# Attention scores in four 32-row tiles of the TensorE array, straight from the keys, in a two-layer graph transformer on eight cores

**Profiler page.** The page is one execution under the profiler, slowest core; times in us unless marked ns, Lnnn a source line. Parts: engine busy times, 40 slices in busy tenths (PEclk is TensorE's granted clock), DMA queues, the critical chain, the costliest instruction groups (busy, mean ns, idle before and its releaser), DMA issues.

```text
span 299.5 us, 5797 instructions; the slowest of 8 cores (296.3 to 299.5 us)
## 1 busy us (share of the span) xinstructions
PE 280.8 (94%) x1846; PEld 247.0 (82%) x1846; DVE 194.4 (65%) x624; ACT 165.3 (55%) x490; POOL 155.1 (52%) x181
## 2 busy tenths in 40 slices
PE   5996979999899999999999989999999999999990
PEld 4885958888688779998889978888899988789990
DVE  2567746767989777774568766236866558534664
ACT  3555655779896957666658667639810227650000
POOL 7000335545888655664386996963992164201431
PEclk9997998999999999999999999999999999999998
DMA  6999774462540226430533440221501110100001
GB/s 145 237 196 251 159 98 95 98 191 56 144 124 0 55 62 154 145 115 24 113 90 112 128 99 0 80 83 53 159 0 55 53 53 1 55 0 0 28 27 53
DMA packets 31038, 26.87 MB, mean 90 GB/s; under 512 B 5152, under 2 KB 30240, under 8 KB 31008
## 3 DMA queue, kind: packets, MB, share of 16 engines
q1 hardware_dynamic: 31008, 26.50, 35.2%
HBM read 17.05 MB, written 3.15 MB: 67 GB/s over the span
## 4 chain that ended last, share of the span: by engine, by line
PE 83%; DMA 4%; DVE 4%; POOL 2%; issue 2%; SPq 2%; ACT 1%; POOLq 0%; ACTq 0%
PE bank L602 17%; PE bank L582 17%; PE bank L475 11%; PE bank L507 10%; PE bank L551 8%; PE bank L472 8%; PE bank L521 4%; PE bank L535 3%; DMA gT<-gT 3%; PE bank L488 2%; SPq L371 2%; DMA stage<-in_L_gnn_Wk_dram 1%; ACT pT L711 1%; PE bank L541 1%; PE bank L460 1%
## 5 line engine op out<-in xcount | busy, mean ns | idle before, releaser
L699 ACT ACTIVATE probs<-scores,neg_max 128x128 f32<-128x128 f32 x160 | 62.2, 396 | 20.8 <-DVE neg_max L891 19.5
L1100 POOL TENSOR_TENSOR probs<-probs,weight 128x512 f32<-128x512 f32 x40 | 40.6, 1040 | 52.4 <-DVE weight L912 49.8
L582 PE MATMUL bank<-xT,w_slot 128*128 128x512 f32 x216 | 51.4, 393 | 0.1
L582 PEld LDWEIGHTS bank<-xT,w_slot 128*128 128x128 f32 x216 | 40.0, 188 | 9.1 <-issue 1.1
L507 PE MATMUL bank<-gT 128*128 128x512 f32 (+2 forms) x168 | 36.4, 365 | 3.0 <-DMA gT<-gT 3.0
L891 DVE CUSTOM_DVE_ANT_0 scores<-bank,adj 128x128 f32<-128x128 f32 x160 | 35.2, 286 | 2.0 <-PE bank L507 1.5
L507 PEld LDWEIGHTS bank<-gT 128*128 128x128 f32 x168 | 27.8, 195 | 8.5 <-DMA gT<-gT 3.3
L475 PE MATMUL bank<-xT,w_slot 128*128 128x512 f32 x135 | 32.5, 392 | 0.0
L699 ACT ACTIVATION_READ_ACCUMULATOR probs<-scores,neg_max 128x1 f32 x160 | 31.0, 194 | 0.0
L475 PEld LDWEIGHTS bank<-xT,w_slot 128*128 128x128 f32 x135 | 25.1, 188 | 5.0
L946 DVE TENSOR_TENSOR gT<-bank,gT 128x512 fp32r<-128x512 f32 x24 | 16.0, 686 | 15.9 <-ACT gT L751 15.8
(11 more groups left out here) (108 smaller groups left out, 545.5 us busy)
## 6 DMA issues: line engine op xcount, KB each, us to landing
stage<-in_L_gnn_w_dram SPq DMA_DIRECT2D x8, 576.0 KB, 4.7
gT<-gT SPq DMA_DIRECT2D x32, 96.0 KB, 3.5
gT<-gT SPq DMA_DIRECT2D x48, 48.0 KB, 2.0
x_nat<-in_x_dram SPq DMA_DIRECT2D x2, 768.0 KB, 7.5
x<-x_nat SPq DMA_DIRECT2D x8, 192.0 KB, 4.7
v<-x SPq DMA_DIRECT2D x8, 192.0 KB, 2.6
out_dram<-xb SPq DMA_DIRECT2D x8, 192.0 KB, 1.9
probs<-in_x_turned_dram SPq DMA_DIRECT2D x3, 256.0 KB, 4.2
```

Of the source, the lines that this page charges most:

```text
L582: mm = pe.matmul(j_bank[:, k % JB, :], w[:, a, c, (m % PIECE) * P:(m % PIECE + 1) * P], xT[:, b, c, :], start=i == 0, stop=i == len(todo) - 1)
L699: op = act.activation(probs[:, n % 2, h, :], scores[:, h, :], ACT.Exp, scale=-1.0, bias=neg_max[:, n % 2, h:h + 1], accum_out=row_sum[:, n ...
L1100: pool.tensor_tensor(probs[:, n % 2, hs, :], probs[:, n % 2, hs, :], weight[:, n % 2, hs].unsqueeze(2).to_broadcast([P, HB, P]), ALU.mult) ...
```

**Timings so far.**

| what | value |
|---|---|
| time, median of 2 runs | 301.04 us (300.65 to 301.44) |
| profiled execution, its own time | 301.23 us |
| its span (slowest core; all cores 296.3 to 299.5) | 299.5 us |
| TensorE matmul (PE) busy | 280.8 us, 94% |
| TensorE weight load (PEld) busy | 247.0 us |
| VectorE (DVE) / ScalarE (ACT) / GpSimd (POOL) busy | 194.4 / 165.3 / 155.1 us |
| PE / DVE / ACT / POOL busy in 0 to 40 us | 33.30 / 24.48 / 20.74 / 10.74 us |
| the same in 40 to 80 us | 36.76 / 28.27 / 28.72 / 19.55 us |
| the same in 80 to 120 us | 39.89 / 32.80 / 30.90 / 28.72 us |
| the same in 120 to 160 us | 40.00 / 25.91 / 25.94 / 24.36 us |
| the chain that ended last, by engine | PE 83%, DMA 4%, DVE 4% |
| score matmuls (line 507) | 168 matmuls, 36.4 us summed |

**Reference program.**

```python
# layer 0, 12 heads of 32
q, k, v = heads(x @ Wq.T), heads(x @ Wk.T), heads(x @ Wv.T + bv)
a = einsum('bhnd,bmhd->bhnm', q, k) * 384 ** -0.5 + adj[:, None]
a = where(all(a == 0, -1), -inf, a); a = nan_to_num(softmax(a))
x = layernorm(x + merge(a @ v) @ Wo.T + bo)
# layer 1, 8 heads of 48
q, k, v = heads(x @ wq + bq), heads(x @ wk + bk), heads(x @ wv + bv)
a = softmax(einsum('bhqd,bhkd->bhqk', q, k) * 48 ** -0.5 + adj[:, None])
h = rmsnorm(x + merge(a @ v) @ wo + bo)
h = rmsnorm(h + silu(h @ w1 + b1) @ w2 + b2)
out = layernorm(x + h)
```

**Change tried.** The block diagonals, their zeros and their DMA copies go. The scores of a step now take the keys where the projections leave them. Each matmul uses 32 rows of the array: in a chunk of 128 rows, head j of the chunk has rows 32j to 32j+31, and its scores go to bank j, so that four matmuls in a row address four row tiles and four banks. For the 12 heads of layer 0 a step has 36 matmuls of 128 columns (3 chunks, 3 parts, 4 tiles) in place of 9 of 512. In layer 1 the weights `wq` and `wk` and their biases are reordered on the way in, as `wv` was: chunks 0 and 1 hold the first 32 rows of each head, chunk 2 the last 16 of two heads per tile. GpSimd makes two copies of the keys' chunk 2, each with the other head's rows multiplied by zero, once per phase, and the matmul of chunk 2 takes both (256 columns). A step of layer 1 has 24 matmuls of 128 columns and 12 of 256 in place of 6 of 384 and 6 of 256.

The scores take four PSUM banks and not three, the projections three and not four (`SB`, `JB`); the feed-forward part gets the fourth score bank back as soon as the last scores are read. Keys have two buffers by phase. A score bank now holds head j of each chunk, and all four banks are finished together at the end of a step's scores.

```diff
--- before.py
+++ after.py
@@ -32,7 +32,8 @@
 FC = FF // P
 PIECE = 3
 HB = 4
-JB = 4
+SB = 4
+JB = 3
 HIGH, LOW = 0, 1
 PARTS = [(HIGH, HIGH), (HIGH, LOW), (LOW, HIGH)]
 HIGHEST = 3.4028234663852886e38
@@ -95,20 +96,7 @@
         self.heads = heads
         self.dh = D // heads
         self.nb = heads // HB
-        self.oc = D // P
         self.scale = float(scale_dim) ** -0.5
-        self.blocks = []
-        for c in range(DC):
-            for h in range(heads):
-                r0, r1 = max(h * self.dh, c * P), min((h + 1) * self.dh, (c + 1) * P)
-                if r0 < r1:
-                    self.blocks.append((c, h, r0 - c * P, r1 - r0))
-        self.runs = []
-        for i, (c, h, _, _) in enumerate(self.blocks):
-            if self.runs and self.runs[-1][0] == c and h // HB == self.runs[-1][3] // HB:
-                self.runs[-1][2] += 1
-            else:
-                self.runs.append([c, i, 1, h])
 
 
 def build(nc, x, x_turned, adj_in, q0, k0, v0, bv0, o0, bo0, q1, bq1, k1, bk1, v1, bv1, o1, bo1,
...
@@ -141,6 +123,7 @@
 
         ident = sb("ident", [P, P])
         minus_half = sb("minus_half", [P, 1])
+        half_mask = sb("half_mask", [P, 2])
         x_nat = sb("x_nat", [P, N, D])
         adj = sb("adj", [P, N, P])
         vectors = {name: sb(name, [P, D]) for name in
@@ -159,14 +142,24 @@
         xT = sb("xT", [P, 2, DC, TOK], F32R)
 
         gT = sb("gT", [P, FC, 2, TOK], F32R)
-        kT = gT[:, 0:DC].rearrange("p m a n -> p (m a n)").rearrange("p (a c n) -> p a c n", a=2, c=DC)
-        qT = gT[:, DC:2 * DC].rearrange("p m a n -> p (m a n)").rearrange("p (a c n) -> p a c n", a=2, c=DC)
-        k_blk = [gT[:, 2 * DC + 3 * i:2 * DC + 3 * i + 3].rearrange("p m a n -> p (m a n)")
-                 .rearrange("p (a b k) -> p a b k", a=2, b=12) for i in range(2)]
+
+
+        k_at, q_at = [0, 6], 3
+        halves_at = {2: [9, 10], 3: [11, 2]}
+
+        def key_rows(ph, a, c):
+            return gT[:, k_at[ph % 2] + c, a, :]
+
+        def query_rows(a, c):
+            return gT[:, q_at + c, a, :]
+
+        def key_halves(ph, a):
+            return gT[:, halves_at[ph][a], :, :]
+
         v = sb("v", [P, G, 4 * P])
         v_tail = [v[:, g, 2 * P:4 * P].rearrange("p (j d) -> p j d", j=HB) for g in range(G)]
         pT = sb("pT", [P, 12, P])
-        oT = sb("oT", [P, 2, 4, P], F32R)
+        oT = sb("oT", [P, 2, DC, P], F32R)
         y = sb("y", [P, 2, D])
         xb = sb("xb", [P, 2, D])
         neg_max = sb("neg_max", [P, 2, 12])
@@ -197,16 +190,20 @@
                   pT[:, :, :].rearrange("p h k -> p (h k)").rearrange("p (c n) -> p c n", c=DC)]
 
         bank = ctx.enter_context(nc.psum_tensor("bank", [P, 8, 512], F32))
-        s_bank = bank[:, 0:3, :]
-        j_bank = bank[:, 3:3 + JB, :]
+        s_bank = bank[:, 0:SB, :]
+        j_bank = bank[:, SB:SB + JB, :]
         o_bank = bank[:, 7, :]
 
-        turn_bank = [[j_bank[:, 1 + c, :] for c in range(DC)], [j_bank[:, 2, :], j_bank[:, 3, :], o_bank]]
+        turn_bank = [[j_bank[:, c, :] for c in range(DC)], [o_bank, s_bank[:, 3, :], j_bank[:, 0, :]]]
+
+        f_banks = [j_bank[:, i, :] for i in range(JB)] + [s_bank[:, 3, :]]
+        F_AT = [k % JB if k < 2 * JB else (k + 1) % 4 for k in range(GROUPS * FC)]
 
 
         const_made = sem("const_made")
         half_made = sem("half_made")
-        blk_zeroed = sem("blk_zeroed")
+        masks_made = sem("masks_made")
+        halves_made = sem("halves_made")
         x_loaded = [sem(f"x_loaded{i}") for i in range(GROUPS)]
         tokens_loaded = [sem(f"tokens_loaded{i}") for i in range(DC + 1)]
         tokens_high = sem("tokens_high")
...
@@ -335,7 +331,11 @@
 
         def gate_bank(t, m):
 
-            return s_bank[:, 1 + m % 2, :] if t == 0 and m < HELD else j_bank[:, (t * FC + m) % JB, :]
+            return s_bank[:, 1 + m % 2, :] if t == 0 and m < HELD else f_banks[F_AT[t * FC + m]]
+
+        def rows_of(kind, ph, a, i):
+
+            return {"X": xT[:, a, i, :], "K": key_rows(ph, a, i), "Q": query_rows(a, i)}[kind]
 
         block = ctx.enter_context(nc.Block())
@@ -354,30 +354,6 @@
 
             def load_vector(name, src, which):
                 sp.dma_start(vectors[name][:, :], src.rearrange("(a d) -> a d", a=1).to_broadcast([P, D])).then_inc(vectors_loaded[which], 16)
-
-            def load_k_blk(n):
-
-                L, ph, g = of(n), n // G, n % G
-                dst = k_blk[n % 2]
-                sp.wait_ge(blk_zeroed, n + 1 if n < 2 else (n - N + 3 if n in (N, N + 1) else 1))
-
-                at_least(sp, s_ready, banks_before(n - 1) if n >= 2 else 0)
-                if L is layer0:
-
-                    sp.wait_ge(high_done, HIGH_NO[("K", ph, DC - 1)] + 1)
-                    sp.wait_ge(j_done, last_use("K", ph))
-                    for j in range(HB):
-                        r = j * L.dh
-                        sp.dma_start(dst[r:r + L.dh].rearrange("p s (c j) k -> p (s c) j k", j=HB)[:, :, j, :].bitcast(F32),
-                                     kT[r:r + L.dh, :, :, g * P:(g + 1) * P].rearrange("p s c k -> p (s c) k").bitcast(F32),
-                                     ).then_inc(k_blk_loaded[n % 2], 16)
-                else:
-                    for i, (c, _, r, rows) in enumerate(L.blocks):
-
-                        sp.wait_ge(high_done, HIGH_NO[("K", ph, c)] + 1)
-                        sp.wait_ge(j_done, USE_NO[("K", ph, c)] + 1)
-                        sp.dma_start(dst[r:r + rows, :, i, :].bitcast(F32),
-                                     kT[r:r + rows, :, c, g * P:(g + 1) * P].bitcast(F32)).then_inc(k_blk_loaded[n % 2], 16)
 
             def store_x1(n):
                 sp.wait_ge(fin_ready, n + 1)
@@ -393,19 +369,14 @@
             load_w("V0")
             load_vector("bo0_b", bo0, 0)
             sp.dma_start(tokens[1], tokens_v[1]).then_inc(tokens_loaded[DC], 16)
-            load_k_blk(0)
             sp.dma_start(x_nat[:, 0:G, :], x_v[0]).then_inc(x_loaded[0], 16)
             load_w("O0")
-            load_k_blk(1)
             sp.dma_start(adj[:, G:N, :], adj_v[1]).then_inc(adj_loaded[1], 16)
-            load_k_blk(2)
             sp.dma_start(x_nat[:, G:N, :], x_v[1]).then_inc(x_loaded[1], 16)
             with nc.allow_non_contiguous_dma(reason="bias columns, 384 or 1536 elements once"):
                 for dst, src in ((bq_c, bq1), (bk_c, bk1), (b1_c, b1)):
                     sp.dma_start(dst[:, :], src.rearrange("(c p) -> p c", p=P)).then_inc(vectors_loaded[1], 16)
             for n in range(STEPS):
-                if n + 3 < STEPS:
-                    load_k_blk(n + 3)
                 if n == 0:
                     for name, src in (("bv1_b", bv1), ("bo1_b", bo1), ("alpha1_b", alpha1), ("gamma1_b", gamma1)):
                         load_vector(name, src, 1)
@@ -492,30 +463,34 @@
 
             def score(n):
                 L, ph, g = of(n), n // G, n % G
-                pe.wait_ge(k_blk_loaded[n % 2], k_blk_count(n))
                 pe.wait_ge(j_done, last_use("Q", ph))
-                for b in range(L.nb):
-                    mine = [r for r in L.runs if r[3] // HB == b]
-                    if n == 1:
-
-                        pe.wait_ge(s_read, b + 1)
-
-                    at_least(pe, pT_ready, banks_before(n - 2) + b + 1 if n >= 2 else 0)
-                    for k, (c, i, m, h) in enumerate(mine):
-                        for a, part in enumerate(PARTS):
-                            col = (h % HB) * P
-                            mm = pe.matmul(s_bank[:, b, col:col + m * P], qT[:, part[0], c, g * P:(g + 1) * P],
-                                           k_blk[n % 2][:, part[1], i:i + m, :],
-                                           start=k == 0 and a == 0, stop=k == len(mine) - 1 and a == 2,
-                                           skip_group_check=len(mine) > 1)
-                    mm.then_inc(s_ready, 1)
+                if L is layer1:
+
+                    pe.wait_ge(halves_made, 2 * (ph - GROUPS + 1))
+
+                at_least(pe, s_read, SB * n)
+
+                at_least(pe, pT_ready, banks_before(n - 1) if n >= 2 else 0)
+                keys = slice(g * P, (g + 1) * P)
+                for c in range(DC):
+                    for part, (a, b) in enumerate(PARTS):
+                        for j in range(SB):
+                            rows = slice(32 * j, 32 * (j + 1))
+                            if L is layer1 and c == DC - 1:
+                                out_, moving = s_bank[:, j, 0:2 * P], key_halves(ph, b)[rows, :, keys]
+                            else:
+                                out_, moving = s_bank[:, j, c * P:(c + 1) * P], key_rows(ph, b, c)[rows, keys]
+                            mm = pe.matmul(out_, query_rows(a, c)[rows, keys], moving, start=c == 0 and part == 0,
+                                           stop=c == DC - 1 and part == 2, skip_group_check=True)
+                            if c == DC - 1 and part == 2:
```

(112 more changed lines are left out.)

**Estimate beforehand.** The prediction took TensorE to bound the kernel from about 45 us on. It summed 301 - 4 (scores) - 4.5 (copies) + 1.5 (bank waits) = 294 us, range 281 to 312 us.

**After the run.** Run time went down by 3.8%.

The changed kernel takes 290.09 us (median), the kernel before 301.54 us in the same set of runs: ratio 0.9621, 95% interval 0.9597 to 0.9645. It is faster by 11.4 us. In some executions, of most kernels here, the cores of one die show a low granted clock and the time is longer; all comparisons leave these out, and where a kernel has no others its cores with the highest clock are used.

What follows compares the result with a forecast made beforehand.

Steps and rivals of the forecast that it cites:

- TensorE bounds the kernel: From about 45 us on, TensorE is busy without a gap in the layer stages; VectorE, ScalarE and GpSimd follow with slack.
- the scores' time counts in full: Layer stages: TensorE's time on scores, 2.18 us a step in layer 0 and 1.85 in layer 1, counts in full.
- The price of a row-tile matmul: Scores: 52 ns each, as the attention matmuls, saves some 2.5 us; 35 ns saves 12 us; likeliest between, 4 us.
- The term of the copies: Early stages: without DMA copies, stalls of 3.0 us before first scores and 2.2 us at first attention go; counted 4.5 us.
- one projection bank less: Projections: one bank less, together with four score banks ready only at the end of the scores, costs small waits, 1.5 us.
- would take back part: If tiles overlap better, at 35 ns, 12 us come off the scores, part of which VectorE (32.80 of 40 us busy) takes back.
- The saving in the scores: Score matmuls of both layers: the likeliest saving lies between 2.5 us and 12 us, taken as 4 us.

**Why the prediction was right, and which of its terms were mis-sized.**

**The main cause is that matmuls in four different row tiles run at once, at 32 ns each.** A step's scores took 2.18 us in layer 0 and 1.85 us in layer 1 as nine and twelve matmuls over the whole array, and take 1.16 and 1.23 us as 36 matmuls of 32 rows. Over 8 + 8 steps that is 8.2 + 5.0 = 13.1 us. With the same 36 matmuls issued one tile after another they took 3.00 us a step in layer 0, and with two tiles in turn 1.77 us: 83, 49 and 32 ns a matmul for one, two and four tiles. The order of issue alone decides whether the change is a gain or a loss: with one tile after another the cores with the highest clock (0.94 to 0.96) spanned 317 to 322 us, those of the kernel before 296.3 to 299.5 us; the longer score groups alone make 29 us of this over the changed kernel.

**That TensorE bounds the kernel was right; that the scores' time counts in full was not.** The prediction had TensorE busy without a gap behind 45 us. It was busy for 94% of the span before and after, with a wait of 0.9 us near 79 us in the kernel before. From the third score group to the sixteenth the score groups save 10.0 us at full clock, and 6.4 us are left at the end; 1.4 of the missing 3.6 us only moved into the group behind the scores, the rest is waits and longer transposes. With two tiles in turn they saved 2.4 us there, and 0.4 us was left.

**The price of a row-tile matmul was mis-sized.** The prediction took 52 ns from the attention matmuls, which have the same 128 columns, worked out 2.5 us saved, 12 us at 35 ns, and settled on 4 us between them. Measured: 32 to 34 ns, 13.1 us saved from start to start. The attention was the right place to look, and the figure was in the profile before: where a projection stands between the transposes and the attention, its 24 matmuls take 0.79 us, 33 ns each. The prediction read the other place, right behind the transposes, where they take 1.24 us because two of their three parts wait 0.24 and 0.33 us for ScalarE's copies. So 52 ns was the pace of ScalarE.

**The term of the copies held.** The prediction gave 4.5 us to the DMA copies of the keys, from waits of 3.0 us at the first scores and 2.2 us at the first attention. With the old matmuls kept and only the copies gone, the kernel took 296.7 us in one execution, 4.1 us less than the kernel before beside it, and the 13 steps behind the start took the same 135.9 us.

**One term was missing, the zero fill.** GpSimd's fill of the block buffers ended at 6.66 us, and VectorE's first cast of weights, 0.36 us long in the changed kernel, took up to 2.81 us beside it. With the fill gone the first projection starts at 4.5 to 5.4 us and not at 6.93. What this is worth at the end was not measured alone.

**The loss was larger than predicted, and mostly of other kinds.** The prediction took off 1.5 us for one projection bank less and for four banks that come ready together. With three projection banks under the old scores the ratio to the kernel before was 1.0013 (0.998 to 1.0046). But that run shows a wait of 1.1 us for a projection bank near 16 us, with waits for key copies behind it; the changed kernel shows the same wait (1.0 to 2.0 us, near 14 us) and has no copies that could hide it. So this part of the term stands, as read from the traces. What else was given back, by the traces:

- The matmul group behind the scores is longer by 0.11 to 0.14 us in 11 of 13 cases, 1.4 us in all: 9 matmuls of a projection take 1.67 to 1.69 us from start to start, and 1.56 to 1.58 us before. The matmuls there go from 32-row tiles back to the whole array. This is moved and not new: in the kernel before the whole array was taken up again behind attention, inside the score group, whose nine matmuls took 2.18 us there and 2.08 us behind a projection.
- Between the third score group and the sixteenth, 2.0 us came at the transposes: 1.1 us as waits in or behind those of the probabilities (the 0.67 us of the next point is one), and 0.95 us at those of x ahead of two score groups, 0.27 us of it idle. In layer 1, with no wait, the 12 transposes of x take 1.46 us and not 1.28 where row-tile scores follow.
- The output projection waits for a chain on other engines: attention, ScalarE's copy of its output, VectorE's split. The scores filled that time. They are 1.0 us shorter, and the wait behind them grew from 0.88 to 1.30 us while a wait of 0.67 us appeared one group earlier.
- The lower clock. In the changed kernel cores 1, 5 and 6 fell to 1.2 GHz (granted clock 0.50 from 70 to 72 us), right behind those two waits; the other five cores, with the same waits, did not. From the third score group to the sixteenth these three took 131.7 to 131.8 us, and cores 3, 4 and 7 took 129.5 us. (Cores 0 and 2 took 132.7 and 131.0 us, with 1.3 to 1.4 us idle inside one score group that nothing in the profile explains.) In windows of the changed kernel (engines' busy us with instruction counts, then the granted clock, the share of DMA and GB/s), core 1 and core 4:

```profile
64.00:72.00 8.00, 5.98 (x81) 4.92 (x80) 7.48 (x30) 7.07 (x28) 6.76 (x9) 0.81 0.37 100
...
64.00:72.00 8.00, 6.65 (x85) 6.13 (x78) 7.49 (x33) 7.07 (x30) 6.49 (x8) 1.00 0.32 100
```

The time is that of the slowest core, so it takes in such a loss: the spans of the profiled execution are 282.8 and 283.3 us on cores 4 and 7, and 288.0 and 288.5 us on cores 1 and 5. The kernel before had low stretches of its own (296.3 us on the core with the highest clock, 299.5 on the slowest), so this is a difference of about 2.5 us, by one execution each, and not of 5.

That VectorE "would take back part" was a step of the prediction too, and a theory tested behind it. VectorE is busy 7.49 of 8 us in the window above, but with one of its larger tasks there left out, the reduction of 1.75 us, the two waits went only from 1.30 to 1.02 us and not at all, and the kernel's ratio was 0.9607 (0.9561 to 0.9652) beside 0.9621. So it is not that task that holds TensorE up. In the trace of the changed kernel on core 4 ScalarE runs four exponentials from 64.07 to 65.61 us, between attention and its copy of the attention's output; that they set the wait was not tried by a run. Nor was what the four banks' being ready together costs.

In stretches, by the mean of the eight cores of one profiled execution each:

| stretch | before, us | after, us |
|---|---|---|
| to the third score group | 44.4 | 38.3 |
| from it to the sixteenth | 136.1 | 130.9 |
| behind it | 117.3 | 116.8 |

The first stretch is 6.2 us shorter, 5.2 of which the run without the copies shows too; the other 1.0 us is what two shorter score groups (2 us) and the earlier start leave after the wait for a bank and small waits of the first transposes; these were not measured apart. The second gives 5.2 us: 6.4 at full clock, less what low clock and idle stretches take on five cores. Together it is 11.8 us in this mean, and 11.4 us by the medians of the slowest core.

The forecast of 294 us lies near 290 partly by luck. The saving in the scores was put at 4 us and is 13.1, and what is given back was put at 1.5 us and is several times that: two errors that cancel in part.

The Trainium skill says on its page "TensorEngine Tiling (Array Packing)", section "Key Properties", that different tiles can load weights and multiply in parallel, and that changing the tiling mode drains TensorE. This trace agrees with the first (83 against 32 ns by order of issue) and shows a cost of 0.11 to 0.14 us where the second would put one.

**What to carry to other kernels.**

Matmuls over 32 rows pay only if neighbours in the queue are in different row tiles and banks: loop over the tile innermost. When you price them by matmuls that are in the profile already, look at every place where these stand, take the shortest time from start to start, and look at what their weight loads wait for: a group that is paced by another engine gives that engine's price (52 ns here, and 33 for the same matmuls elsewhere). Where two candidate prices put the result on either side, a short run of the candidate order settles it. When buffers and their copies go, count also what filled the buffers, and what shared an engine's time with that. When a group of matmuls becomes shorter, look for the chain on other engines that it used to cover, and count what remains of it as a wait.

**What the runs showed of the hardware that was not expected.**

- Moving columns are not the price of four-tile matmuls. In layer 1 a third of the 36 have 256 columns and not 128, and the step takes 1.23 us and not 1.16. In the single records of a layer 0 group the four matmuls of a round start 0 to 7 ns apart, and inside the group the next round comes 110 ns after the last. The attention matmuls of the kernel before, in four column tiles, start 6 to 7 ns apart and in rounds of 109 ns: the same pace.
- One tile after another, a 32-row matmul of 128 float32r columns costs 83 ns, two tiles in turn 49 ns, four tiles 32 ns, the ends of the group taken in: the step from two to four tiles gives less than the step from one to two. The Trainium skill's page "TensorE: Matmul & The Clock Gate", section "Measured speedup vs the span model", counts about 4 ns for each further tile in a round; this trace agrees, with starts 0 to 7 ns apart inside a round. The same section has 3.07 times for four row tiles of 512 columns; here it is 83 / 32 = 2.6 times, at 128 columns. The runs don't separate the weight loads from the issue of the matmuls, so what fills the 110 ns between rounds is open.
- Going from tiles to the whole array, the next group is longer by 0.10 to 0.14 us, whether the tiles were of 32 rows (scores) or of 32 columns (attention). From column tiles to row tiles nothing shows: the scores take 1.16 us behind attention and 1.15 behind a projection.
- A fill by GpSimd held VectorE up. VectorE's cast of 128 x 384 elements took 0.36 us on all eight cores without the fill. Beside it, the cast took 1.4 to 2.8 us and ended at the same 6.87 us on all cores, wherever it had started (4.1 to 5.5 us), 0.2 us behind the end of the fill.
- With the tiles one after another the granted clock was low without idle time: on core 2 it was 0.91 of full speed from 60 to 100 us and 0.84 from 100 to 140 us, while TensorE was busy for 39.87 and 39.89 of 40 us. In the changed kernel the same matmuls, tiles in turn, show 1.00 from 80 to 160 us on the slowest core. Since other cores had a clock of 0.81 to 0.87 in all four executions of that order, how much of it belongs to the order is not certain.
